# Second cross-attention: looks, splits and loads of the weight pieces in other turns, and the transfer queue without loops

## The chip, the cores and the metric

The kernel runs on one core of one Trainium2 chip. The metric is the device time in microseconds (us). The engines are TensorE (PE in the rows, with its weight loads as PEld), VectorE (DVE), ScalarE (ACT), GpSimd (POOL) and SyncE (SP), which here does nothing but wait and issue transfers.

## What is computed

Two transformer blocks on a 2048 x 512 activation: each is a cross-attention and a feed-forward part, with residual sums. Cut to the two attentions:

```python
# layer 0: 16 heads of 128 for queries, keys and values, queries and keys rms-normed
q, k = rmsnorm(x @ Wq, gq), rmsnorm(ctx @ Wk, gk);  v = ctx @ Wv
x = x + softmax(q @ k.T / sqrt(128)) @ v @ Wo
...
# layer 1, the second attention: 16 query heads share 8 key and value heads, no norms, a mask
q, k, v = ln(x) @ Wq, ctx @ Wk, ctx @ Wv
x = x + softmax(where(mask, q @ k.T / sqrt(128), -inf)) @ v @ Wo
```

There are 8 sequences (batches) of 256 rows; the context has 256 rows each. Everything is float32 outside.

## The kernel before

Float32 products are made from float16 halves: each operand is split in a high and a low half, and three matmuls replace one. So probabilities, projections and weights all pass through a "high" step on one engine (ACT or POOL) and a "low" step on DVE.

**Turns.** `attention` is called once for each layer, with names that begin with `l0x_` and `l1x_`. The 16 heads are worked on in 4 groups of 4, and in a group the 8 batches follow each other: 32 turns in a layer, numbered here as group.batch, 0.0 to 3.7. The bodies of a turn (`pe_body`, `act_body`, `dve_body`, `pool_body`, driven by `groups`) are written out for all turns. In a turn PE makes the projections, the scores and the values of the running pipeline and the output product; the body `i` finishes attention `i` and begins attention `i + 1`.

**Probabilities.** For each head, ACT takes the exponential, DVE the reciprocal of its row sum, POOL the high half, DVE the low half (L934, `halves`), SP turns both halves round with a transposing transfer (`sp_flip`, L1181, `probsT`), and PE uses the result in `pe_values` (`out<-probsT`). There are two buffers of `halves` for four heads, so POOL's high half of heads 2 and 3 waits for the transfers of heads 0 and 1. In layer 0 SP also turns the keys round (`sp_k`, L1172, `kT`), and PE's scores wait for them.

**Weights of the next group.** During group g the weights of group g + 1 are prepared from a float32 stage. They are `NP` pieces of 512 columns: 12 in layer 0, 10 in layer 1 (4 of Wq, 1 of Wk, 1 of Wv, 4 of Wo). DVE looks for the largest value of each (`look`, L373), folds these into four (L418), SP sends them through DRAM to every partition (L424, L429), and DVE works out scales in nine steps (`prepare_step`, L445 and on) that lie among its steps of a turn. Then ACT and DVE split the pieces (`split_hi`, L410; `split_lo`, L499). The slots for this are the calls `piece(0)` to `piece(4)` in `act_body` and `dve_body` (in layer 0 DVE has only the first four). `LOOK` turns are for looks, the turn `LOOK` is for the preparation, and from `SPLIT = LOOK + 1` on are the splits: two looking turns and turns 2, 3 and 4 in layer 1, three and 3, 4 to 6 in layer 0. When the splits are done SP loads the group after.

**SP's queue.** It is one list of waits and transfers in program order. In both layers most of it is in loops over batches and groups (`sp.Fori`), so the waits compare with registers. Behind each wait before a turning transfer stands `settle`, an increment of a semaphore that nobody waits for. In layer 1 all four loads of the group after stand in one place, behind the flips of the last split turn (`group_of`). In layer 0 they stand in three places (`load_behind`).

Of the kernel before, what the change touches and what calls it, by code (L numbers as in the profile page):

```python
# [16 lines left out]
B, S = 8, 256  # L17
# [6 lines left out]
NG = H // HG  # L24
# [76 lines left out]
def settle(eng, passed):  # L101


    eng.sem_inc(passed, 1)
# [229 lines left out]
def attention(nc, io, g, layer, xT, stage, s_stage, x_arrived=None, ternary=None, tail=None, begun=0, moments=None,  # L334
# [9 lines left out]
    rms = layer == 0  # L344
    KV, WK, pieces, starts = layout(layer)
    NI = NG * B
    NP = starts[4]

    LOOK, PER_LOOK, PER_SPLIT = (3, 4, 4) if rms else (2, 5, 5)
    scratch = io["tops"][layer]  # L350
    SPLIT = LOOK + 1
    SPLIT_END = SPLIT + NP // PER_SPLIT
    AHEAD = 1 if rms else 2
    with Scope(nc, f"l{layer}x") as top:
        if W is None:
# [4 lines left out]
        def load(sp, group, which=(0, 1, 2, 3)):  # L360
            load_weights(sp, io, layer, stage, s_stage, group, which)
# [14 lines left out]
        s = top  # L376
# [10 lines left out]
            mask_add = s.sb("mask_add", [P, B, S + 1])  # L387
            any_valid = s.sb("any_valid", [P, B])
        s_now = s.sem("now")
        s_passed_sp = s.sem("passed_sp")  # L390
        s_mat, s_row, s_tops, s_prep, s_whi, s_wlo = (s.sem(n) for n in ("mat", "row", "tops", "prep", "whi", "wlo"))
        s_proj, s_square, s_sum, s_var, s_root, s_gain, s_copied, s_scaled, s_pfac = (
            s.sem(n) for n in ("proj", "square", "sum", "var", "root", "gain", "copied", "scaled", "pfac"))
# [11 lines left out]
        def split_hi(act, group, par, n):  # L405

            act.wait_ge(s_prep, PREP * (group + 1))
            if group > 0:
                act.wait_ge(s_y, 2 * B * (group - 1) + 2)
            nc.scalar.activation(W[:, ds(par, 1), HI, ds(n * 512, 512)].rearrange("p a c -> p (a c)"),  # L410
                                 stage[:, ds(n * 512, 512)], ACT.Copy,
                                 scale=piece_scale[:, ds(n, 1)]).then_inc(s_whi, 1)
# [753 lines left out]
        def sp_k(sp, a, tt):  # L1166

            sp.wait_ge(s_k_lo, 2 * a + tt + 1)
            settle(sp, s_passed_sp)
            sp.wait_ge(s_score, 4 * a)  # L1170
            settle(sp, s_passed_sp)
            sp.dma_start_transpose(kT[:, tt, :, :, :].rearrange("p a h k -> p (a h) k"),  # L1172
                                   k_halves[:, tt, :, :, :].rearrange("p a h d -> p (a h d)")).then_inc(s_kflip[tt], 16)

        def sp_flip(sp, i, h):

            sp.wait_ge(s_pt_lo, 4 * i + h + 1)
            settle(sp, s_passed_sp)
            sp.wait_ge(s_att, 2 * i - 1 + h // 2)
            settle(sp, s_passed_sp)  # L1180
            sp.dma_start_transpose(probsT[:, h, :, :, :, :].rearrange("p a t k q -> p (a t k) q"),  # L1181
                                   halves[:, h % 2, :, :, :].rearrange("p a t s -> p (a t s)")).then_inc(s_flip[h], 16)

# [29 lines left out]
        def _(sp):  # L1213
            if rms:
# [4 lines left out]
                def flips(i, ahead=True):  # L1219
                    for h in range(HG):  # L1220
                        sp_flip(sp, i, h)
                    if ahead:
                        keys(i + 1)
# [10 lines left out]
                def load_behind(i, group, which):  # L1234

                    flips(i)
                    sp.wait_ge(s_wlo, NP * (group - 1) + starts[which[-1] + 1])
                    settle(sp, s_passed_sp)
                    load(sp, group, which)

                keys(1)
                sp.wait_ge(s_wlo, NP)
                load(sp, 1)
                with sp.Fori(0, NG - 2) as hg:
                    with sp.Fori(0, LOOK) as b:
                        flips(hg * B + b + 1)
                    prepared(hg * B + LOOK + 1, hg + 1)
                    flips(hg * B + SPLIT + 1)
                    for n, which in enumerate(((0,), (1, 2), (3,))):
                        load_behind(hg * B + SPLIT + 2 + n, hg + 2, which)  # L1250
                with sp.Fori(0, LOOK) as b:
                    flips((NG - 2) * B + b + 1)
                prepared((NG - 2) * B + LOOK + 1, NG - 1)
                flips((NG - 2) * B + SPLIT + 1)
# [33 lines left out]
                    sp_flip(sp, i, h)  # L1288

            def group_of(hg, more):  # L1290
                with sp.Fori(0, LOOK) as b:
                    flips(hg * B + b + 2)
                sp_row(sp, hg + 1)
                sp_tops(sp, hg + 1)
                with sp.Fori(LOOK, SPLIT_END) as b:
                    flips(hg * B + b + 2)
                if more:
                    sp.wait_ge(s_wlo, NP * (hg + 2))
                    load(sp, hg + 2)
                with sp.Fori(SPLIT_END, B) as b:  # L1300
                    flips(hg * B + b + 2)

            sp.wait_ge(s_wlo, NP)
            load(sp, 1)
            flips(1)
            with sp.Fori(0, NG - 2) as hg:
                group_of(hg, True)
            group_of(NG - 2, False)

            sp.wait_ge(s_wlo, NP * NG)  # L1310
            tail.sync(sp)
            with sp.Fori(0, B - 1) as b:
                flips((NG - 1) * B + b + 2)
            sp.wait_ge(s_stage, 64 * NG)
            for h in range(HG):
# [22 lines left out]
        def _(act):  # L1338
# [21 lines left out]
                act_body(act, i, parB, bA is not None, parA, extra)  # L1360

            def extra_split(group, b, n):
                split_hi(act, group, group % 2, (b - SPLIT) * PER_SPLIT + n)

            def extra_last(b, n):
                if b < 2 and n in (2, 4):
# [16 lines left out]
        def _(dve):  # L1383
# [38 lines left out]
                dve_body(dve, i, b, parB, bA, parA, extra, new_group, None if new_group is None else new_group % 2)  # L1422

            def extra_look(group, b, n):
                look(dve, group, b * PER_LOOK + n)

            def extra_split(group, b, n):
                piece = (b - SPLIT) * PER_SPLIT + n
                split_lo(dve, group, group % 2, piece, group * NP + piece + 1)

            def extra_last(b, n):
# [1088 lines left out]
```

## Time and profile before

| | us |
|---|---|
| median of three runs (2181.14 to 2182.73) | 2181.46 |
| the profiled execution | 2180.06 |
| its span | 2178.8 |
| PE busy in the span | 1995.8 |
| DVE busy | 1528.7 |
| ACT busy | 1134.4 |
| POOL busy | 757.2 |

The profiled execution took 1.3 us more than its span, and 1.4 us less than the median. Layer 0's attention lies at about 72 to 790 us of the span, layer 1's at 1075 to 1690. A turn is measured from the first matmul of its projections to that of the next. PE's matmuls overlap in the records, so that a turn in which PE never waits is read as busy throughout.

### The profile page before, as it was taken

To read this page: it belongs to the slowest core of one execution; us is meant where nothing else is said; L and a number is where in the kernel's file an instruction comes from. 1 tells how busy PE (TensorE), PEld (TensorE's weight loads), DVE (VectorE), ACT (ScalarE), POOL (GpSimd) and SP (SyncE) were. 2 spreads that over 40 slices of the span, in tenths; PEclk is the share of its full clock that TensorE was granted. 3 is DMA by queue.
4 is the path that set the end of the run, shared out by engine and by line. 5 is a ranking of instruction groups with operands and counts; after the bars stand their busy time and mean duration, and the time that the engine had idled before them with its cause. 6 is when DMAs were issued, how large, how long until landed. Compare 5 with 4: busy or idle time off the path is not lost. (4 is left out here: it accounts for less than half of the span.)

```text
span 2178.8 us, 37490 instructions
## 1 busy us (share of the span) xinstructions
PE 1995.8 (92%) x11876; PEld 1163.1 (53%) x11876; DVE 1528.7 (70%) x3525; ACT 1134.4 (52%) x2340; POOL 757.2 (35%) x1396
## 2 busy tenths in 40 slices
PE   2899999999999946999689999999998998999999
PEld 1455555555555522444466676667765554444444
DVE  7688788888877867999878687687667896221221
ACT  4566656656666766777635445444443686111211
POOL 1465555656555514565133333333333000000000
PEclk9899999999999977999799999999999999999999
DMA  4333443545443362000043434333433640000000
GB/s 178 97 83 88 113 73 73 117 87 83 101 114 73 74 188 92 0 0 0 16 102 59 103 63 105 55 61 59 85 59 59 150 110 27 11 10 20 3 16 19
DMA packets 368323, 153.97 MB, mean 71 GB/s; under 512 B 341986, under 2 KB 344034, under 8 KB 366626
## 3 DMA queue, kind: packets, MB, share of 16 engines
q1 hardware_dynamic: 368016, 151.99, 30.3%
q8 instruction: 81, 1.33, 0.3%
q14 instruction: 82, 0.66, 0.1%
q10 hardware_dynamic: 144, 0.00, 0.0%
HBM read 63.84 MB, written 4.21 MB: 31 GB/s over the span
## 5 line engine op out<-in xcount | busy, mean ns | idle before, releaser
L765 ACT ACTIVATE l0x_probs<-l0x_score,l0x_bias,l0x_gain_q 128x256 f32<-128x256 f32 x256 | 142.0, 564 | 163.3 <-DVE l0x_bias L900 162.8
L765 ACT ACTIVATE l1x_probs<-l1x_masked,l1x_bias 128x256 f32<-128x256 f32 x256 | 127.7, 500 | 149.5 <-DVE l1x_halves L934 89.0
L75 PE MATMUL l1x_proj<-l_xT,l1x_W 128*128 128x256 f16 x1536 | 180.5, 275 | 2.8 <-DVEq L1192 2.8
L75 PE MATMUL l0x_proj<-l_w,all_cT 128*128 128x512 f16 x768 | 179.3, 384 | 2.8 <-DVEq L1192 2.8
L1099 POOL TENSOR_SCALAR l1x_recip_up<-l1x_recip,l1x_mask_now 128x2 f32<-128x2 f32 x128 | 45.8, 358 | 383.3 <-DVE l1x_recip L915 274.2
L75 PE MATMUL l0x_out<-l_w,l0x_oT 128*128 128x512 f16 x768 | 177.3, 381 | 0.0
L75 PE MATMUL l1x_out<-l1x_W,l1x_oT 128*128 128x512 f16 x768 | 171.3, 380 | 0.0
L75 PE MATMUL l0x_proj<-l_w,l_xT 128*128 128x512 f16 x768 | 171.0, 379 | 0.0
L75 PEld LDWEIGHTS l1x_proj<-l_xT,l1x_W 128*128 128x128 f16 x1536 | 151.5, 99 | 34.9 <-issue 3.7
L934 DVE SCALAR_TENSOR_TENSOR l0x_halves<-l0x_probs,l0x_recip_up,l0x_halves 128x256 f16<-128x256 f32 x256 | 112.5, 481 | 49.1 <-POOL l0x_halves L1103 48.2
L1123 POOL TENSOR_TENSOR l0x_root<-l0x_variance,all_minus_half 128x4 f32<-128x4 f32 x128 | 137.1, 1071 | 10.7
L934 DVE SCALAR_TENSOR_TENSOR l1x_halves<-l1x_probs,l1x_recip_up,l1x_halves 128x256 f16<-128x256 f32 x256 | 116.3, 496 | 34.3 <-POOL l1x_halves L1103 34.2
L907 DVE CUSTOM_DVE_ANT_0 l1x_masked<-l1x_score,l1x_mask_now,l1x_coef_now 128x256 f32<-128x256 f32 x256 | 111.1, 480 | 33.3 <-PE l1x_score L75 31.7
L2420 DVE SCALAR_TENSOR_TENSOR f_hid<-f_up,f1t_fac,f_silu 128x512 f32<-128x512 f32 x44 | 33.0, 751 | 142.3 <-PE f_up L75 142.3
L1099 POOL TENSOR_SCALAR l0x_recip_up<-l0x_recip 128x2 f32<-128x2 f32 x128 | 31.9, 250 | 281.1 <-DVE l0x_recip L915 221.4
L1103 POOL TENSOR_SCALAR l1x_halves<-l1x_probs,l1x_recip_up 128x256 f16<-128x256 f32 x256 | 124.2, 497 | 11.9
L75 PE MATMUL f_gate<-f_xT,f_gu 128*128 (+1 forms) x528 | 122.7, 383 | 2.4 <-PEq L2110 2.4
L1103 POOL TENSOR_SCALAR l0x_halves<-l0x_probs,l0x_recip_up 128x256 f16<-128x256 f32 x256 | 119.4, 479 | 11.9
L75 PEld LDWEIGHTS l0x_proj<-l_w,l_xT 128*128 128x128 f16 x768 | 75.1, 98 | 90.6
L75 PE MATMUL f_up<-f_xT,f_gu 128*128 (+1 forms) x528 | 121.1, 379 | 0.0
L75 PEld LDWEIGHTS l1x_out<-l1x_W,l1x_oT 128*128 128x128 f16 x768 | 75.3, 98 | 84.6 <-issue 1.0
L75 PEld LDWEIGHTS l0x_proj<-l_w,all_cT 128*128 128x128 f16 x768 | 75.9, 99 | 82.7 <-issue 7.2
(263 smaller groups left out, 4420.0 us busy)
## 6 DMA issues: line engine op xcount, KB each, us to landing
mid_stage<-in_gu_idxT SPq DMA_DIRECT2D x32, 344.0 KB, 4.9
mid_stage<-in_wq SPq DMA_DIRECT2D x8, 1024.0 KB, 5.3
mid_stage<-in_wo SPq DMA_DIRECT2D x8, 1024.0 KB, 9.2
mid_stage<-in_down_idxT SPq DMA_DIRECT2D x34, 128.0 KB, 2.6
all_x<-in_x SPq DMA_DIRECT2D x4, 1024.0 KB, 15.0
l_xT<-in_out_wT SPq DMA_DIRECT2D x4, 1024.0 KB, 13.8
out_x<-all_x SPq DMA_DIRECT2D x16, 256.0 KB, 2.0
mid_stage<-in_gate_wT SPq DMA_DIRECT2D x3, 1024.0 KB, 5.3
```

Of the source, the lines that this page charges most:

```text
L75: mm = pe.matmul(out, lhs(a, k), rhs(b, k), start=first and n == 0, stop=last and n == len(passes) - 1)
L765: ins = nc.scalar.activation(probs[:, h % 2, qt, :], src, ACT.Exp, bias=bias[:, h, qt:qt + 1], scale=gain_q[:, qt, h:h + 1] if rms else -1 ...
L907: ins = nc.vector.tensor_tensor_reduce(masked[:, h % 2, qt, :], score_ps[h % 2][:, qt, :], mask_now[:, 0:S], coef_now[:, 0:1], 3.0e38, ALU ...
L934: ins = nc.vector.scalar_tensor_tensor(out=halves[:, h % 2, LO, qt, :], in0=probs[:, h % 2, qt, :], scalar=recip_up[:, h, qt:qt + 1], in1= ...
L1099: nc.gpsimd.tensor_scalar(recip_up[:, h, :], recip[:, h, :], PROB_UP if rms else mask_now[:, S:S + 1], 1.0, ALU.mult, ALU.mult).then_inc(s ...
L1103: ins = nc.gpsimd.tensor_scalar(halves[:, h % 2, HI, qt, :], probs[:, h % 2, qt, :], recip_up[:, h, qt:qt + 1], 1.0, ALU.mult, ALU.mult)
L1123: nc.gpsimd.tensor_tensor(root[:, n, :], variance[:, n, :], g.minus_half[:, 0:HG], ALU.pow).then_inc(s_root, 1)
L2420: nc.vector.scalar_tensor_tensor(out=hid[:, f % 2, :], in0=up_ps[f % 2][:, :], scalar=fac[:, 3:4], in1=silu[:, f % 2, :], op0=ALU.mult, op ...
```

## The change

- In layer 1, `LOOK, PER_LOOK, PER_SPLIT` become 3, 4, 4, as in layer 0. Looks go to turns 0 to 2, the preparation to turn 3, the splits to turns 4, 5 and 6 (4, 4 and 2 pieces). `SPLIT_END` is rounded up, as 4 does not divide 10, and the slots without a piece do nothing.
- In layer 1, SP loads Wq of the group after behind the flips in turn 6, Wk and Wv one turn later and Wo another turn later, each when the split of its own piece is done.
- In both layers SP's loops are written out, and `settle` is gone from this function.

```diff
-    LOOK, PER_LOOK, PER_SPLIT = (3, 4, 4) if rms else (2, 5, 5)
+    LOOK, PER_LOOK, PER_SPLIT = 3, 4, 4
...
-    SPLIT_END = SPLIT + NP // PER_SPLIT
+    SPLIT_END = SPLIT - (-NP // PER_SPLIT)
...
         def sp_flip(sp, i, h):
 
             sp.wait_ge(s_pt_lo, 4 * i + h + 1)
-            settle(sp, s_passed_sp)
             sp.wait_ge(s_att, 2 * i - 1 + h // 2)
-            settle(sp, s_passed_sp)
             sp.dma_start_transpose(probsT[:, h, :, :, :, :].rearrange("p a t k q -> p (a t k) q"),
...
             def group_of(hg, more):
-                with sp.Fori(0, LOOK) as b:
+                for b in range(0, LOOK):
                     flips(hg * B + b + 2)
                 sp_row(sp, hg + 1)
                 sp_tops(sp, hg + 1)
-                with sp.Fori(LOOK, SPLIT_END) as b:
+                for b in range(LOOK, SPLIT + 1):
                     flips(hg * B + b + 2)
-                if more:
-                    sp.wait_ge(s_wlo, NP * (hg + 2))
-                    load(sp, hg + 2)
-                with sp.Fori(SPLIT_END, B) as b:
-                    flips(hg * B + b + 2)
+                for n, which in enumerate(((0,), (1, 2), (3,))):
+                    flips(hg * B + SPLIT + n + 3)
+                    if more:
+                        sp.wait_ge(s_wlo, NP * (hg + 1) + starts[which[-1] + 1])
+                        load(sp, hg + 2, which)
...
             def extra_look(group, b, n):
-                look(dve, group, b * PER_LOOK + n)
+                if b * PER_LOOK + n < NP:
+                    look(dve, group, b * PER_LOOK + n)
...
             def extra_split(group, b, n):
                 piece = (b - SPLIT) * PER_SPLIT + n
+                if n >= PER_SPLIT or piece >= NP:
+                    return
                 split_lo(dve, group, group % 2, piece, group * NP + piece + 1)
```

The other edits are of the same two kinds: the rest of the `Fori` loops of this function, `settle` in `sp_k` and in `load_behind`, and the same bound in ACT's `extra_split`.

DVE's order in layer 1, where turn 0.2 begins before. `l1x_tops` are the looks, `l1x_mat_tops` the fold, `l1x_top` the first step of the preparation, `l1x_halves` the low halves.

```order
1402 L373 TENSOR_REDUCE l1x_tops<-mid_stage 128x1
1403 L934 SCALAR_TENSOR_TENSOR l1x_halves<-l1x_probs,l1x_recip_up,l1x_halves 128x256 x2
1404 L373 TENSOR_REDUCE l1x_tops<-mid_stage 128x1
1405 L418 TENSOR_REDUCE l1x_mat_tops<-l1x_tops 128x1 x4
1406 L953 SCALAR_TENSOR_TENSOR l1x_qT<-l1x_proj,l1x_qT 128x512
```

The same place one turn later in the changed kernel, where turn 0.3 begins.

```order
1430 L373 TENSOR_REDUCE l1x_tops<-mid_stage 128x1
1431 L914 RECIPROCAL l1x_recip<-l1x_rowsum 128x2
1432 L933 SCALAR_TENSOR_TENSOR l1x_halves<-l1x_probs,l1x_recip_up,l1x_halves 128x256 x2
1433 L373 TENSOR_REDUCE l1x_tops<-mid_stage 128x1
1434 L914 RECIPROCAL l1x_recip<-l1x_rowsum 128x2
1435 L966 SCALAR_TENSOR_TENSOR all_x<-l1x_out,l1x_factor,all_x 128x512
1436 L933 SCALAR_TENSOR_TENSOR l1x_halves<-l1x_probs,l1x_recip_up,l1x_halves 128x256 x2
1437 L966 SCALAR_TENSOR_TENSOR all_x<-l1x_out,l1x_factor,all_x 128x512
1438 L933 SCALAR_TENSOR_TENSOR l1x_halves<-l1x_probs,l1x_recip_up,l1x_halves 128x256 x2
1439 L417 TENSOR_REDUCE l1x_mat_tops<-l1x_tops 128x1 x4
1440 L952 SCALAR_TENSOR_TENSOR l1x_qT<-l1x_proj,l1x_qT 128x512
```

The fold now follows the last low half at once; before, looks lay between and behind these. In the turns 0.0 and 0.1 the changed order still has five looks each, as before, and two in 0.2: twelve for ten pieces, since `piece(4)` takes a piece which the next turn looks at again.

SP's order in layer 1 before, from the fold's transfers of a group to the loads and the flips behind them (the row L1181 stands four times in each loop, with a register row between).

```order
217 L424 DMA tops<-l1x_mat_tops 128x4
218 L428 REGISTER_ALU
219 L429 DMA l1x_all_tops<-tops 128x512
220 L1295 UNCONDITIONAL_BRANCH
221 L1295 ISA
222 L1179 ISA
223 L1181 DMA_TRANSPOSE l1x_probsT<-l1x_halves 128x8x128
```

```order
232 L1298 REGISTER_ALU
233 L326 ISA
234 L326 DMA mid_stage<-in_wq 128x4x512
235 L326 ISA
236 L326 DMA mid_stage<-in_wk 128x2x256
237 L326 DMA mid_stage<-in_wv 128x2x256
238 L329 ISA
239 L329 DMA mid_stage<-in_wo 128x4x512
```

And in the changed kernel.

```order
138 L428 DMA l1x_all_tops<-tops 128x512
139 L1176 DMA_TRANSPOSE l1x_probsT<-l1x_halves 128x8x128 x12
140 L326 DMA mid_stage<-in_wq 128x4x512
141 L1176 DMA_TRANSPOSE l1x_probsT<-l1x_halves 128x8x128 x4
142 L326 DMA mid_stage<-in_wk 128x2x256
143 L326 DMA mid_stage<-in_wv 128x2x256
144 L1176 DMA_TRANSPOSE l1x_probsT<-l1x_halves 128x8x128 x4
145 L329 DMA mid_stage<-in_wo 128x4x512
146 L1176 DMA_TRANSPOSE l1x_probsT<-l1x_halves 128x8x128 x12
```

The register and branch rows are gone, and each load stands alone right behind the fourth flip of a turn. The order of PE's matmuls is the same in both kernels.

## Rows read from the trace of the kernel before

**Rows 1.** The page, parts 1 to 3: busy time, 40 slices, instruction queues.

```profile
PE 1995.8 (92%) x11876; PEld 1163.1 (53%) x11876; DVE 1528.7 (70%) x3525; ACT 1134.4 (52%) x2340; POOL 757.2 (35%) x1396
...
PE   2899999999999946999689999999998998999999
...
q8 instruction: 81, 1.33, 0.3%
q14 instruction: 82, 0.66, 0.1%
```

**Rows 2.** Windows by turn, layer 1: length, busy PE, PEld, DVE, ACT, POOL.

```profile
1134.80:1153.05 18.25, 18.25 (x134) 12.92 (x133) 15.51 (x51) 6.75 (x20) 6.22 (x14) 1.00 0.32 59
1153.05:1172.91 19.86, 18.57 (x134) 12.77 (x133) 14.89 (x44) 10.66 (x29) 6.75 (x14) 1.00 0.35 67
1172.91:1210.64 37.73, 36.81 (x265) 25.68 (x264) 30.09 (x81) 19.45 (x53) 12.93 (x28) 1.00 0.51 126
1228.89:1248.57 19.68, 18.42 (x134) 12.85 (x132) 12.44 (x36) 7.84 (x23) 6.22 (x14) 1.00 0.28 55
1453.62:1473.21 19.59, 18.57 (x133) 12.76 (x132) 14.71 (x43) 10.95 (x29) 5.96 (x14) 1.00 0.35 68
1473.21:1510.09 36.88, 36.83 (x266) 25.69 (x265) 30.06 (x80) 19.14 (x51) 13.36 (x28) 1.00 0.30 58
```

**Rows 3.** Window of 29 turns, 0.1 to 3.5, of layer 1.

```profile
1116.55:1657.61 541.06, 531.97 (x3830) 373.30 (x3828) 405.27 (x1156) 240.74 (x669) 182.79 (x406) 1.00 0.36 71
```

**Rows 4.** PE's waits, 1116 to 1690 us: total, times, longest.

```profile
PE l1x_out L75 <- DMA l1x_probsT<-l1x_halves: 15.3, 14, 4.1
```

**Rows 5.** Timeline (start, duration, wait before) of DVE, turn 0.1.

```profile
1130.86 0.86 DVE L934 SCALAR_TENSOR_TENSOR l1x_halves<-l1x_probs,l1x_recip_up,l1x_halves 128x256 f16<-128x256 f32 x2
```

**Rows 6.** Timeline, 1144 to 1156 us, the preparation (turn 0.2).

```profile
1147.12 1.08 DVE L445 TENSOR_REDUCE l1x_top<-l1x_all_tops 128x4 f32<-128x512 f32 x1 [0.78 <-DMA l1x_all_tops<-tops]
...
1151.04 0.86 DVE L934 SCALAR_TENSOR_TENSOR l1x_halves<-l1x_probs,l1x_recip_up,l1x_halves 128x256 f16<-128x256 f32 x2
...
1152.13 3.33 SPq L1181 DMA_TRANSPOSE l1x_probsT<-l1x_halves  x2
```

**Rows 7.** Timeline of SP, 1141 to 1144 us: last flip, fold's two transfers.

```profile
1139.79 1.23 SPq L1181 DMA_TRANSPOSE l1x_probsT<-l1x_halves  x1
1141.33 0.35 SPq L424 DMA_DIRECT2D tops<-l1x_mat_tops  x1
1143.01 0.33 SPq L429 DMA_DIRECT2D l1x_all_tops<-tops  x1
```

**Rows 8.** DMA issues over the span: times, median us to landing.

```profile
l1x_probsT<-l1x_halves SPq DMA_TRANSPOSE x128, 3.1
```

**Rows 9.** DMA, 1233.9 to 1238.8 us (turn 0.7): queue, then us to landing.

```profile
q8 instruction: 1, 0.02, 1.1%
...
l1x_probsT<-l1x_halves SPq DMA_TRANSPOSE x1, 4.8
```

**Rows 10.** Windows, layer 0: 29 turns, and one turn without a wait.

```profile
107.08:752.93 645.85, 633.31 (x3714) 363.91 (x3712) 522.03 (x1121) 414.86 (x975) 369.35 (x669) 1.00 0.42 90
463.01:484.79 21.78, 21.78 (x131) 12.49 (x128) 18.35 (x39) 13.22 (x32) 12.69 (x23) 1.00 0.47 73
```

**Rows 11.** PE's waits, 80 to 790 us (layer 0).

```profile
PE l0x_score L75 <- DMA l0x_kT<-l0x_k_halves: 11.0, 15, 1.1
```

**Rows 12.** Timeline of SP, 430 to 434 us, two key transfers, in a loop.

```profile
431.49 2.73 SPq L1172 DMA_TRANSPOSE l0x_kT<-l0x_k_halves  x2
```

**Rows 13.** Timeline of SP, 654 to 656 us, the same, written out.

```profile
654.27 2.65 SPq L1172 DMA_TRANSPOSE l0x_kT<-l0x_k_halves  x2
```

**Rows 14.** The line of settle: its records on SP.

```profile
L104 SPq EVENT_SEMAPHORE  x646: 17/17/6828, 72.0 to 1680.7; - x162
```

**Rows 15.** DMA, 206.5 to 212 us, a load issued behind turning transfers.

```profile
mid_stage<-in_wq SPq DMA_DIRECT2D x1, 1024.0 KB, 5.1
l0x_kT<-l0x_k_halves SPq DMA_TRANSPOSE x2, 2.7
```

More of the change, by code:

```diff
@@ L389, in attention @@
         s_now = s.sem("now")
-        s_passed_sp = s.sem("passed_sp")
         s_mat, s_row, s_tops, s_prep, s_whi, s_wlo = (s.sem(n) for n in ("mat", "row", "tops", "prep", "whi", "wlo"))
@@ L1177, in sp_flip @@
             sp.wait_ge(s_pt_lo, 4 * i + h + 1)
-            settle(sp, s_passed_sp)
             sp.wait_ge(s_att, 2 * i - 1 + h // 2)
-            settle(sp, s_passed_sp)
             sp.dma_start_transpose(probsT[:, h, :, :, :, :].rearrange("p a t k q -> p (a t k) q"),
@@ L1237, in load_behind @@
                     sp.wait_ge(s_wlo, NP * (group - 1) + starts[which[-1] + 1])
-                    settle(sp, s_passed_sp)
                     load(sp, group, which)
@@ L1243, in _ @@
                 load(sp, 1)
-                with sp.Fori(0, NG - 2) as hg:
-                    with sp.Fori(0, LOOK) as b:
+                for hg in range(0, NG - 2):
+                    for b in range(0, LOOK):
                         flips(hg * B + b + 1)
@@ L1250, in _ @@
                         load_behind(hg * B + SPLIT + 2 + n, hg + 2, which)
-                with sp.Fori(0, LOOK) as b:
+                for b in range(0, LOOK):
                     flips((NG - 2) * B + b + 1)
@@ L1290, in group_of @@
             def group_of(hg, more):
-                with sp.Fori(0, LOOK) as b:
+                for b in range(0, LOOK):
                     flips(hg * B + b + 2)
@@ L1305, in _ @@
             flips(1)
-            with sp.Fori(0, NG - 2) as hg:
+            for hg in range(0, NG - 2):
                 group_of(hg, True)
@@ L1311, in _ @@
             tail.sync(sp)
-            with sp.Fori(0, B - 1) as b:
+            for b in range(0, B - 1):
                 flips((NG - 1) * B + b + 2)
@@ L1362, in extra_split @@
             def extra_split(group, b, n):
-                split_hi(act, group, group % 2, (b - SPLIT) * PER_SPLIT + n)
+                if (b - SPLIT) * PER_SPLIT + n < NP:
+                    split_hi(act, group, group % 2, (b - SPLIT) * PER_SPLIT + n)
             def extra_last(b, n):
```

## Prediction

> **What bounds the kernel now.** The page first [rows 1]: PE is busy for 1995.8 of 2178.8 us, and nine tenths or more in most slices of the two attentions, while no other engine passes 70%. So the reader looks for the places where PE stands still, not for shorter work. Next the windows by turn [rows 2]. In layer 1 a turn in which nothing is late takes 18.25 us, all PE. Over 29 turns the window is 541.06 us [rows 3]; 29 x 18.25 is 529.25, so 11.8 us is all that lateness costs there. PE's waits name the one releaser [rows 4]: the transfers that turn the probabilities, 15.3 us in 14 waits, the last two of which lie in the ending turn, outside the window. Three kinds of late turns can be told apart.
>
> - The turn behind the preparation: 19.86 us in 0.3 and 19.59 in 2.3 [rows 2], 1.6 and 1.3 too long. The third, turn 1.3, lies between these; together about 4.5.
> - The two turns behind splits: 37.73 us for 0.4 and 0.5, 36.88 for 2.4 and 2.5 [rows 2], 1.23 and 0.38 over two clean ones. With group 1 between these, about 2.4.
> - The rest, about 4.9, lies in turns where nothing was added, such as 0.7 with 19.68 us [rows 2]. There a transfer landed 4.8 us after its issue, where the median of 128 is 3.1 [rows 8], and in the same stretch one packet of PE's own instructions (q8, 0.02 MB) went through the same DMA engines [rows 9]. It comes once in a turn or so, 81 times in all [rows 1], and costs something only when it falls on the end of a turning transfer that PE waits for.
>
> Layer 0 has the same bound: a clean turn is 21.78 us, 29 turns are 645.85, so 14.2 us is lost [rows 10], and PE waits 15 times for the turned keys, 11.0 us [rows 11]. The stages behind the attentions are not touched.
>
> How late may a flip be? In turn 0.1 the low half of head 0 ends at 1130.86 + 0.86 = 1131.72, 3.08 ahead of the next turn's start at 1134.80 [rows 2, 5]. Behind the preparation it ends at 1151.90, only 1.15 ahead of 1153.05 [rows 2, 6]: 1.93 later. The turn lost 1.61, so the slack before PE feels a late flip is about 0.3 us.
>
> **The change part by part.**
>
> *Looks.* One takes 0.68 us, and the five in turns 0 and 1 cost nothing: turn 0.2, which carries the last of them, is 18.25 us with 15.51 of DVE [rows 2]. The changed order puts five again in 0.0 and 0.1 and two in 0.2, so two more in each of three groups, 4.1 us of DVE in all, at places that are covered by the same idle time. I take 0; if that cover were gone, they would cost at most their own 4.1.
>
> *Preparation.* Its nine steps move from turn 2 to turn 3, the same steps at the same places, so the loss moves with it to turn 0.4, 1.4 and 2.4. But it gets smaller. DVE waits 0.78 us for the folded values [rows 6] before a reduction of 1.08 us. SP could send them when its last flip was out, at 1139.79 + 1.23 = 1141.02, and sent them at 1141.33 [rows 7]: 0.31 us of branch and register work, which goes. No look stands before the fold now, so SP stays the limit, and the wait of 0.78 covers the whole 0.31. Gain 0.31 x 3 = 0.9.
>
> *Splits.* Before, five pieces in each of two turns, now 4, 4 and 2. The four that lie ahead of the exponential of head 3 on ACT are the same four; the fifth lay behind it and cost nothing. So two turns of a group keep their loss, and the third, with two pieces, I take as clean. Bounds: 0 gain, or the whole 2.4. I take 0, since the removed piece is the harmless one.
>
> *Waits of a flip.* The trace does not show a flip without `settle`. It shows 646 records of it on SP [rows 14], two for each of 320 turning transfers and six more. In a loop, the distance of two key transfers is 2.73 - 1.23 = 1.50 us [rows 12], written out it is 2.65 - 1.23 = 1.42 [rows 13]. Of the 1.42, 1.23 is the transfer's own issue and 0.19 the two waits with their increments. In layer 1, the low half that ends at 1151.90 is answered at 1152.13 [rows 6], 0.23 later. So without loops and `settle` a flip can gain between 0 and 0.23 us. I take one of two steps away: 0.07 for a flip, 0.15 where a register step goes too.
>
> *Where that counts, layer 1.* The chain to a late PE goes over two flips, since POOL's high half of head 3 needs the buffer that head 1's transfer reads. So a turn that is late by DVE's work gains 0.14: three preparing turns (0.4) and six split turns (0.8). The ends of the pipeline, where PE waits for every flip, give 0.3. Turns with a hit by q8 give nothing, since the packet stands at PE's place in its program and the landing waits for it. Layer 1: 0.9 + 0.4 + 0.8 + 0.3 = 2.4.
>
> *Layer 0.* Each of the 15 waits for keys [rows 11] follows two key transfers in a row: 0.15 at the first and 0.15 at the second, if SP is the limit as in [rows 12], 0.07 if DVE's second half is. Taking 0.2, 3.0 us. Bounds 15 x 0.07 = 1.0, and 15 x 0.3 = 4.5.
>
> *Loads.* The stage is loaded in three parts, each right behind head 3's flip, which has 0.3 us of slack. The same was done in layer 0 behind two key transfers: they landed in 2.7 us, the value of most [rows 15], and the load of 1 MB took 5.1. So 0 for six places. Wo is the last, behind the fourth flip of turn 1.0 (and 2.0), so at about 1141.02 - 1134.80 = 6.2 us of the turn [rows 2, 7]; with 5.1 us it is there at 11.3. The first look stands behind head 0's low half, which ends 3.08 before the turn does [rows 5], at 15.2. DVE does not wait.
>
> *Code.* SP's written-out queue is some 640 records, and the queues for instructions move 1.33 MB in 81 packets for PE and 0.66 MB in 82 for the others [rows 1]. At the size of PE's, 1.33 MB for twice 11876 instructions, 56 bytes each, this is 36 KB, four or five packets more at most. I take 0.3 us for what they hit.
>
> Weighed against this, the Trainium skill (DMA: Bandwidth & Descriptors, "Anatomy of one DMA — SWDGE (gpsimd) path") says that a transfer's fixed cost is mostly the confirmation of the last byte, with about 50 ns of dispatch; by that rule, taking instructions from ahead of a transfer would give 0.05 for each, and the sum below would be near 2.5 us. In [rows 12, 13] the steps between two issues are 0.27 and 0.19 and not 0.05, so I stay with the rows.
>
> Sum: 2.4 + 3.0 - 0.3 = 5.1 us. Against the profiled execution 2180.06 - 5.1 = 2175.0; the median is 1.4 higher, so 2176.4.
>
> **The rivals.**
>
> *A. The issue gets no shorter, or lateness is set elsewhere.* The wait on SP may take the same time as one instruction less would have given, and many key transfers in layer 0 may be held by a q8 packet whose place is PE's. Then only the preparation's 0.9 and a few tenths stay: a gain of 0.5 to 2.5, 2180.0 in the middle. For it: 81 packets, and 4.9 us lost to them in layer 1 alone. Against: [rows 12, 13] show that SP is itself the limit between key transfers.
>
> *B. The loads hit the flips (slower).* A load's packets share the 16 DMA engines with head 3's flip ahead of it, which lands only 3.1 us after its issue. If that landing grew by as much as the packet in turn 0.7 made it grow, 1.7 us, of which 0.3 is slack, each of six places would cost 1.4, together 8.4, against a gain of 5.1: 3.3 us slower, 2184.8; it decides from 0.85 + 0.3 us a place on. Against: [rows 15].
>
> *C. The change does not do what it says.* It says three batches of looks; the order shows 5, 5 and 2 with two pieces looked at twice, in each group. If two looks were on the path after all (their turn is the one ahead of the preparation), 4.1 us come back and 2180.5 is left.
>
> *D. Better than forecast.* Splits spread thinner save their whole 2.4, of which 0.8 is counted above, and a flip that is issued earlier slips ahead of the q8 packet in a turn like 0.7, 1.4 us: 5.1 + 1.6 + 1.4 = 8.1, 2173.4.
>
> **How the numbers follow.** Forecast (gain 3.5 to 7): 0.50. A: 0.28. B: 0.06. C: 0.06. D: 0.10. The predicted time is that of the forecast, 2176.4. The range takes in D with some of layer 0's upper bound, and A and C up to gains of 0.7, and leaves out B: 2172.6 to 2180.8. A measurement of this kernel can tell 0.2%, 4.4 us, from no change; that border lies at 2177.1, inside the forecast's own range: of its 0.50 I count 0.38 beyond the border, with D 0.48 faster. Slower needs more than B's middle, 0.04. The rest, 0.48, is within.
>
> **What would show it.** Right: key transfers in layer 0 at distances of 1.35 or less, the flip 0.16 behind the low half or less, PE's wait for keys down from 11.0 to about 8; in layer 1 turn 0.3 at 18.25 and 0.4 at about 19.4, the wait of 0.78 at about 0.45, turns 0.5 and 0.6 a little long, 0.7 still late by its packet. Wrong: turn 0.4 at 19.9 or more, a landing of head 3's flip over 3.5 in turns 0.6, 0.7 or 1.0, a wait of DVE for the stage in turn 1.0 or 2.0, and SP's issues at the old distances.

## The result and the profile after

The changed kernel takes 2170.41 us in the median (2169.58 to 2172.01), the kernel before 2181.43 on the same chip: a ratio of 0.9947, with an interval of 0.9935 to 0.9959. It is faster by 11.0 us by the medians, and 11.6 by the ratio, where 5.1 were forecast, and 2170.4 lies below the range.

The page after, parts 1 to 3, against [rows 1]:

```profile
span 2169.7 us, 36710 instructions
...
PE 1991.5 (92%) x11876; PEld 1161.7 (54%) x11876; DVE 1529.6 (70%) x3531; ACT 1134.5 (52%) x2340; POOL 765.8 (35%) x1396
...
q8 instruction: 81, 1.33, 0.3%
q14 instruction: 80, 0.66, 0.1%
```

PE has the same 11876 matmuls, and the packets of instructions (q8, q14) are no more than before: the written-out queue costs none. The span is 9.1 us shorter. The same windows as [rows 3, 10] (length, then busy time of PE, PEld, DVE, ACT and POOL) say where:

```profile
1111.46:1648.54 537.08, 531.17 (x3829) 373.65 (x3828) 407.65 (x1162) 240.24 (x669) 186.88 (x406) 1.00 0.38 72
```

```profile
107.62:747.38 639.76, 632.89 (x3714) 364.01 (x3712) 520.79 (x1121) 415.64 (x975) 372.67 (x669) 1.00 0.43 91
```

Layer 1's 29 turns went from 541.06 to 537.08, layer 0's from 645.85 to 639.76: 4.0 and 6.1 us, against 2.4 and 3.0 forecast. Of layer 1's 4.0, the three turns behind the preparation give 1.3, the turns behind splits take 0.7 back (turn 1.6, which was late before, is one of them now), and 3.4 lie in turns where nothing was added (0.7, 1.2, 1.6, 1.7 and 3.2 before, 0.7 alone now). (The stretches ahead of the two windows are together 1.0 us longer, which no run here explains.) PE's waits for the two kinds of transposed tiles, in the windows of [rows 4, 11]:

```profile
PE l1x_out L75 <- DMA l1x_probsT<-l1x_halves: 12.1, 12, 4.1
```

```profile
PE l0x_score L75 <- DMA l0x_kT<-l0x_k_halves: 5.7, 8, 1.1
```

The wait for keys fell from 11.0 us in 15 times to 5.7 in 8. Next the turns of layer 1's first group, against [rows 2]; they are 0.1 to 0.6, with 0.4 (the fourth line) behind the preparation and 0.5 and 0.6 behind splits:

```profile
1111.46:1129.71 18.25, 18.25 (x134) 12.92 (x132) 15.27 (x41) 7.61 (x23) 6.29 (x14) 1.00 0.30 58
1129.71:1147.96 18.25, 18.25 (x134) 12.91 (x132) 15.27 (x41) 7.61 (x23) 6.29 (x14) 1.00 0.31 59
1147.96:1166.21 18.25, 18.25 (x134) 12.92 (x132) 14.15 (x50) 6.79 (x20) 6.24 (x14) 1.00 0.34 63
1166.21:1185.28 19.07, 18.41 (x133) 12.84 (x132) 14.46 (x43) 10.61 (x28) 6.77 (x14) 1.00 0.35 66
1185.28:1203.92 18.64, 18.42 (x134) 12.87 (x133) 14.98 (x41) 10.18 (x28) 7.28 (x14) 1.00 0.30 58
1203.92:1222.56 18.64, 18.40 (x133) 12.84 (x132) 14.97 (x41) 8.94 (x26) 7.36 (x14) 1.00 0.48 114
```

The last view is the timeline, and it shows the cause. Of the preparing turn (start, duration), against [rows 6]:

```profile
1159.80 1.08 DVE L444 TENSOR_REDUCE l1x_top<-l1x_all_tops 128x4 f32<-128x512 f32 x1 [0.30 <-DMA l1x_all_tops<-tops]
...
1163.72 0.85 DVE L933 SCALAR_TENSOR_TENSOR l1x_halves<-l1x_probs,l1x_recip_up,l1x_halves 128x256 f16<-128x256 f32 x2
...
1164.60 3.40 SPq L1176 DMA_TRANSPOSE l1x_probsT<-l1x_halves  x2
```

The low half ends at 1163.72 + 0.85 = 1164.57, and SP's transfer starts at 1164.60: 0.03 us behind it, where it was 0.23. All 128 flips of each layer stand at 0.03 in the median, for each of the four heads; before it was 0.23 for head 0 and 0.16 for the others. Two key transfers in a row, against [rows 12, 13], are about 2.58 - 1.23 = 1.35 apart, where they were 1.50 and 1.42:

```profile
649.23 2.58 SPq L1169 DMA_TRANSPOSE l0x_kT<-l0x_k_halves  x2
```

SP's own records in the two traces give the reason. Before, two records of 17 ns stood ahead of the transfer: an increment that carries the wait for the low half, and an increment that carries the other wait (for a buffer that had been read long before). At the flip of [rows 6] they start at 1151.92 and 1152.07, with a register step between them in the loop, and the transfer at 1152.13 waits for nothing. Now the other wait is an instruction of its own ahead, and the transfer itself carries the wait for the low half. So nothing at all stands between the event and the transfer.

### The profile page after: what moved, and what is told of

It reads as the page before. It is cut to its first block and busy times, and to the rows that moved or that the text cites. A ratio compares the mean times of both kernels' runs of the same rounds, so it can differ in the third digit from the quotient of the medians.

```text
span 2169.7 us, 36710 instructions
## 1 busy us (share of the span) xinstructions
PE 1991.5 (92%) x11876; PEld 1161.7 (54%) x11876; DVE 1529.6 (70%) x3531; ACT 1134.5 (52%) x2340; POOL 765.8 (35%) x1396
```

## The experiments

All are edits of the changed kernel, except the first; the last stands on the one ahead of it. "Lag" is the time from the end of a low half to SP's transfer, the median of a layer's 128 flips.

**The plan alone.** Before, with the changed batches, splits and loads; loops and `settle` stay.

```
-    LOOK, PER_LOOK, PER_SPLIT = (3, 4, 4) if rms else (2, 5, 5)
+    LOOK, PER_LOOK, PER_SPLIT = 3, 4, 4
...
+                for n, which in enumerate(((0,), (1, 2), (3,))):
+                    flips(hg * B + SPLIT + n + 3)
...
```

> The kernel before with layer 1's new plan alone (looks, preparation and splits in the new turns, loads in three places); SP's loops and the increments behind the waits stay. Theory (the gain is the shorter way from a low half to its flip): flips still 0.24 and 0.16 us behind the low half, layer 0 unchanged, 2179 to 2181 us. Rival (the new plan carries layer 1's part, some 4 us): 2177 us or less.

Measured: 2182.32, ratio 1.0005 (0.9996 to 1.0014). The plan and the three loads give nothing that these runs can tell; the theory had named 2179 to 2181.

**Settle back.** The changed kernel, written out, with the increments in both layers.

```
             sp.wait_ge(s_pt_lo, 4 * i + h + 1)
+            settle(sp, s_passed_sp)
             sp.wait_ge(s_att, 2 * i - 1 + h // 2)
+            settle(sp, s_passed_sp)
```

> The changed kernel with the increment behind each wait of a flip and a key transfer put back in both layers; the queue stays written out and the plan is the new one. Theory: every flip is 0.16 us behind its low half again instead of 0.03, which costs 6 to 8 us of the 11: 2176 to 2179 us. Rival (writing the loops out and the new plan are the gain): 2170 to 2172 us.

Measured: 2182.12, ratio 0.9997 (0.9988 to 1.0006). Lag 0.16 for all heads. The whole gain is gone, more than the theory's 6 to 8 us: everything that the change gives comes with these increments' removal, and writing out the loops gives nothing by itself (though it takes head 0's lag from 0.23 to 0.16). Of this kernel, the low half of the preparing turn and its answer:

```profile
1169.92 0.85 DVE L934 SCALAR_TENSOR_TENSOR l1x_halves<-l1x_probs,l1x_recip_up,l1x_halves 128x256 f16<-128x256 f32 x2
...
1170.93 3.39 SPq L1181 DMA_TRANSPOSE l1x_probsT<-l1x_halves  x2
```

1170.93 - (1169.92 + 0.85) = 0.16. Loops without `settle`, the fourth corner, weren't tried: in a loop the transfer would have to carry a wait against a register.

**The old plan, the rest changed.**

```
-    LOOK, PER_LOOK, PER_SPLIT = 3, 4, 4
+    LOOK, PER_LOOK, PER_SPLIT = (3, 4, 4) if rms else (2, 5, 5)
...
-                for n, which in enumerate(((0,), (1, 2), (3,))):
...
```

> The changed kernel with layer 1's old plan (five looks in two turns, preparation in turn 2, five splits in two turns, all loads in one place); the queue is written out and without increments. Theory: flips at 0.03 us, so nearly the whole gain stays: 2170.5 to 2172.5 us. Rival (the plan carries layer 1's 4 us): 2174 us or more.

Measured: 2170.48, ratio 0.9946 (0.9932 to 0.9959), as the changed kernel. So the plan gives nothing that these runs can tell with a short lag either.

**The two waits swapped**, so that the late one is the instruction of its own and the transfer carries the other.

```
-            sp.wait_ge(s_pt_lo, 4 * i + h + 1)
             sp.wait_ge(s_att, 2 * i - 1 + h // 2)
+            sp.wait_ge(s_pt_lo, 4 * i + h + 1)
```

> The changed kernel with the two waits of each flip and key transfer written in the other order, so that the wait for the low half is an instruction of its own and the transfer carries the wait that has long been fulfilled. The number of instructions stays. Theory: what counts is that the late wait sits on the transfer itself; with the order turned the flip comes 0.09 to 0.10 us behind the low half and about half of the settle cost comes back: 2173 to 2175 us. Rival (only the number of SP's instructions counts): 0.03 us and 2170.4 us as in the changed kernel.

Measured: 2173.57, ratio 0.9959 (0.9946 to 0.9973); lag 0.07, of which the timeline shows 1164.31 - (1163.38 + 0.85) = 0.08:

```profile
1163.38 0.85 DVE L933 SCALAR_TENSOR_TENSOR l1x_halves<-l1x_probs,l1x_recip_up,l1x_halves 128x256 f16<-128x256 f32 x2
1164.31 1.24 SPq L1176 DMA_TRANSPOSE l1x_probsT<-l1x_halves  x1
```

The same instructions in another order of waits: 0.05 us more of lag, and some 2.7 us of time (0.0012 of 2181.4; the two intervals overlap, so this step alone would not be settled). In the trace the late wait is a record of 17 ns ahead of the transfer, and the transfer carries the other.

**Settle in layer 0 only, and in layer 1 only.**

```
+            if rms:
+                settle(sp, s_passed_sp)
```

> The changed kernel with the two increments put back ahead of each turning transfer of layer 0 only (192 key and flip transfers); layer 1 as changed. Theory: layer 0's share of the gain goes and nothing else. Its 29 turns came down by 6.1 us (645.85 to 639.76) in the changed kernel, and put back in both layers they stood at 13.4 us of excess against 8.1: so 5 to 6 us back, 2175 to 2176.5, with layer 1's 29 turns at 537 and layer 0's at 645. Rival, that the layers are not additive because the packets of instructions fall elsewhere with each change: then layer 1's 29 turns move too, by over 1.5 us, and the time is outside 2174 to 2178.

> The changed kernel with the increments put back in layer 1 only. Theory: layer 1's share goes. With them in both layers layer 1's 29 turns cost 4.8 us more than changed (12.6 of excess against 7.8), and the ends of the pipeline a few tenths: 2175 to 2176, layer 0's 29 turns at 640, the low half of a flip answered in layer 1 after 0.16 us and in layer 0 after 0.03. The two kernels with one layer each should add up to the 11.7 us that both layers cost together. Rival: not additive, a sum of under 9 or over 14.

Measured: 0.9975 (0.9966 to 0.9984) with layer 0's, 0.9971 (0.9961 to 0.9982) with layer 1's. Against 0.9947 these are 6.1 and 5.2 us, together 11.3, and both at once cost 10.9 (0.9997): the layers add up. The lags are as expected, 0.16 in the one layer and 0.03 in the other. In the first, layer 0's 29 turns stand 13.2 us over clean ones, and 8.1 in the changed kernel. The second's profile does not show its loss in layer 1 (its turns are 7.1 over clean ones, 7.8 in the changed kernel); its median does, and in that profile DVE waits for a fold once, 0.3 us, where with the increments in both layers it waits three times, 2.4 us in all. In the profiles of the other kernels of this document (the last two aside), layer 1's 29 turns stand 5.8 to 8.0 us over clean ones at a lag of 0.03, and 11.5 to 12.6 at 0.16; layer 0's stand 8.1 to 10.3 and 13.2 to 15.5 over. So one profile is good to a microsecond or two, this one of layer 1 is further off, and the sum of the layers is settled by the medians.

**The increments put ahead of the late wait.** As many instructions as with `settle`, none between the late event and the transfer.

```
-            sp.wait_ge(s_pt_lo, 4 * i + h + 1)
             sp.wait_ge(s_att, 2 * i - 1 + h // 2)
+            settle(sp, s_passed_sp)
+            settle(sp, s_passed_sp)
+            sp.wait_ge(s_pt_lo, 4 * i + h + 1)
```

> The changed kernel with the same two increments per transfer, but both put ahead of the wait that comes last, between the other wait and it: as many instructions as before the change, none of them between the last wait and the transfer. Theory (it is the distance from the late event to the transfer that costs): lag 0.03 us as changed, 2170.5, within 1 us of the changed kernel; where two key transfers follow each other and queue work is the limit a tenth may come back, so at most 2172.5. Rival (the increments themselves cost, by SP's time or by the number of instructions that are fetched): the lag would not matter and the time is 2180 to 2182.

Measured: 2169.58, ratio 0.9946 (0.9933 to 0.9958), with a lag of 0.03:

```profile
1163.98 0.86 DVE L934 SCALAR_TENSOR_TENSOR l1x_halves<-l1x_probs,l1x_recip_up,l1x_halves 128x256 f16<-128x256 f32 x2
...
1164.87 1.24 SPq L1181 DMA_TRANSPOSE l1x_probsT<-l1x_halves  x1
```

The rival falls: it is not the number of instructions, nor SP's own time, but what stands behind the last wait. Here key transfers are again 2.64 - 1.23 = 1.41 apart, as with `settle`, and that costs nothing that these runs can tell (0.06 to 0.08 us more at the 14 places where one key transfer follows the other at once would be about 1 us, below what these intervals tell):

```profile
650.76 2.64 SPq L1172 DMA_TRANSPOSE l0x_kT<-l0x_k_halves  x2
```

**Four increments**, three of them behind the second wait.

```
             sp.wait_ge(s_pt_lo, 4 * i + h + 1)
+            settle(sp, s_passed_sp)
             sp.wait_ge(s_att, 2 * i - 1 + h // 2)
+            settle(sp, s_passed_sp)
+            settle(sp, s_passed_sp)
+            settle(sp, s_passed_sp)
```

> The changed kernel with four increments per transfer, one between the two waits and three behind the second, so that the distance from the low half to the transfer is about 0.29 us instead of 0.03 (it was 0.16 with two). Theory: the time follows this distance. 11.7 us for the first 0.13 us is 0.9 us for each hundredth, as long as flips are late at the same number of places, and more places become late as the slack of 0.3 us goes: 2192 at least. Rival (the cost saturates, since only the places that were already late pay): 15 late keys of layer 0 and some 12 late turns of layer 1 at 0.13 or 0.26 each, 4 to 7 us more, 2186 to 2189.

Measured: 2190.4 beside 2179.41, ratio 1.0051 (1.0038 to 1.0064), 2192.5 at the common 2181.4; the lag is 1176.80 - (1175.66 + 0.86) = 0.28.

```profile
1175.66 0.86 DVE L934 SCALAR_TENSOR_TENSOR l1x_halves<-l1x_probs,l1x_recip_up,l1x_halves 128x256 f16<-128x256 f32 x2
...
1176.80 3.38 SPq L1185 DMA_TRANSPOSE l1x_probsT<-l1x_halves  x2
```

PE's wait for keys with `settle` back, and in this kernel, in the window of [rows 11]:

```profile
PE l0x_score L75 <- DMA l0x_kT<-l0x_k_halves: 9.7, 14, 1.2
```

```profile
PE l0x_score L75 <- DMA l0x_kT<-l0x_k_halves: 16.0, 21, 1.5
```

Four lags in one row, against the kernel before: 0.03 gives -11.6 us, 0.07 -8.9, 0.16 -0.7, 0.28 +11.1. From the second on this is close to 1 us of time for each hundredth of lag. The number of instructions between the event and the transfer is 0, 1, 2 and 4 in these kernels, so each costs 0.05 to 0.07 us. The rival's 4 to 7 us more are refuted, with its way of counting places.

**What is left of the late turns.** The prediction gave two reasons for them, and each was tried by moving the work. First the fold's wait of DVE: steps 0 and 1 of the preparation behind the first reciprocal and the second low half of the attention's output.

```
-                    prepare(0)
                     dve_recip(dve, a, 0)
-                prepare(1)
                 if B_:
                     dve_attention(dve, i, 1)
+                prepare(0)
+                prepare(1)
```

> The changed kernel with the first two steps of layer 1's preparation put behind the first reciprocal and the second half of the attention's output on VectorE, so that VectorE does not stand at the fold while SP's two small transfers are on their way. Theory of the preparation (turns 0.4, 1.4 and 2.4 are late because VectorE waits 0.3 to 0.8 us for the folded values and does 1.1 to 2.4 us of work ahead of the low half of head 0): the order of the same steps takes the wait away, the three turns lose 0.83 + 1.38 + 0.98 us now and would lose at most half: 1.5 to 3 us faster, 2167.5 to 2169. Rival: the nine steps' own work is what makes the low half of head 0 late, then the turns stay where they are, within 0.5 us of the changed kernel.

Then ACT's part of the splits: two pieces and one ahead of head 3's exponential, the fourth behind it.

```
-                for n in range(3):
+                for n in range(2):
                     piece(n)
                 if A:
                     act_exp(act, a, 2, parA)
-                piece(3)
+                piece(2)
                 if A:
                     act_exp(act, a, 3, parA)
+                piece(3)
                 piece(4)
```

> The changed kernel with the ScalarE halves of the split moved in layer 1: two pieces instead of three ahead of head 2's exponential, one instead of one between it and head 3's, the fourth behind head 3's. So three pieces and not four are ahead of head 3. Theory, the prediction's (the pieces ahead of head 3's exponential make its flip late): the six split turns lose 0.38 us each now, 2.3 together, and a piece less takes more than that away: those turns at 18.25, the kernel 2 to 2.5 us faster. Rival: VectorE takes the split's second half in the same place ahead of head 3's low half and would now wait for the fourth piece there; then the turns stay late or get later.

> Both of the above in one kernel. Theory: they act on different turns, so they add: 3.5 to 5.5 us under the changed kernel, 2165 to 2167, and 0.7% or more under the kernel before. Rival: packets of PE's instructions fall in the same turns and hide it; then the time is within 1 us of the better of the two.

Measured in this order: 2168.81, 2170.68 and 2171.33, ratios 0.9941 (0.9926 to 0.9957), 0.9954 (0.9939 to 0.9969) and 0.9945 (0.9928 to 0.9962): none differs from the changed kernel beyond the intervals, and the 3.5 to 5.5 us of both together did not come. Turn 0.4 of the first and turn 0.5 of the second are as late as they were (19.07 and 18.64):

```profile
1164.67:1183.81 19.14, 18.41 (x133) 12.85 (x132) 14.47 (x43) 10.61 (x28) 6.79 (x14) 1.00 0.35 66
```

```profile
1185.56:1204.16 18.60, 18.41 (x133) 12.85 (x132) 14.98 (x41) 10.17 (x28) 7.24 (x14) 1.00 0.30 58
```

Both reasons fall: the wait for the fold is gone from the first kernel, and its turns stay (the rival there, the steps' own work, is taken up in the last run); with a piece less ahead of head 3's exponential the second kernel's turns stay too. What the rows of the changed kernel's late turns have, and clean turns don't, is more of POOL: 7.28 and 7.36 us in the turns 0.5 and 0.6, 6.29 in turns 0.1 and 0.2. The timeline of the changed kernel, at head 3's high half in turn 0.6:

```profile
1206.64 0.36 POOL L1098 TENSOR_SCALAR l1x_recip_up<-l1x_recip,l1x_mask_now 128x2 f32<-128x2 f32 x1 [1.26 <-DMA l1x_probsT<-l1x_halves]
...
1207.10 1.44 POOL L1102 TENSOR_SCALAR l1x_halves<-l1x_probs,l1x_recip_up 128x256 f16<-128x256 f32 x2
1207.45 0.74 DVE L498 SCALAR_TENSOR_TENSOR l1x_W<-mid_stage,l1x_piece_scale,l1x_W 128x512 f16<-128x512 f32 x1
...
1208.57 1.02 DVE L933 SCALAR_TENSOR_TENSOR l1x_halves<-l1x_probs,l1x_recip_up,l1x_halves 128x256 f16<-128x256 f32 x2 [0.38 <-POOL l1x_halves L1102]
```

Head 3's high half takes 1.44 us here and 0.93 in other turns: beside it runs DVE's part of a split, which reads two operands from SBUF (`mid_stage` and `l1x_W`). Of the 32 high halves of head 3, five take 1.44 and the others 0.93. The five are in split turns, of which there are six; the sixth, 1.6, was late by a packet already. A high half is two instructions of 0.48 us. In this trace twelve of POOL's 256 start while such a piece runs, five of head 3 and seven of head 1, and these twelve are the ones of about 1 us; none of the others is over 0.64.

**Head 3's low half first.** In layer 1, DVE's fourth piece goes behind it.

```
-                piece = (b - SPLIT) * PER_SPLIT + n
-                if n >= PER_SPLIT or piece >= NP:
+                piece = (b - SPLIT) * PER_SPLIT + min(n, 3)
+                if n == (3 if not rms else 4) or piece >= NP:
...
```

> The changed kernel with one thing moved: in the split turns of layer 1 VectorE takes the low half of head 3 first and the fourth piece's second half behind it. Where it stood, that piece ran beside GpSimd's high half of head 3, and the same two GpSimd instructions took 1.44 us there and 0.93 in a turn without it (1208.54 - 1207.10 and 1133.38 - 1132.45); moving ScalarE's part of the splits, as tried before, left the turns at 18.63. New theory (VectorE's piece, which reads two operands from SBUF, holds GpSimd back for 0.51 us): the high half takes 0.93, head 3's low half starts 0.5 us earlier, more than the 0.38 that the turn is late, and turns 0.5, 0.6, 1.5, 1.6, 2.5 and 2.6 take 18.25: 2.3 us less, 2167.5 to 2168.5. Rival: the projections' low halves behind it on VectorE (qT and kT) now stand behind the piece and make PE wait for them, 0.2 us or more a turn: no gain, the wait changes its name.

Measured: 2167.17, ratio 0.9931 (0.9915 to 0.9947). The high half takes 0.94 and turns 0.5 and 0.6 are clean, as are 1.5, 2.5 and 2.6; only the sixth split turn, 1.6, is still 1.48 late, by its packet:

```profile
1207.01 0.94 POOL L1102 TENSOR_SCALAR l1x_halves<-l1x_probs,l1x_recip_up 128x256 f16<-128x256 f32 x2
1207.98 1.02 DVE L933 SCALAR_TENSOR_TENSOR l1x_halves<-l1x_probs,l1x_recip_up,l1x_halves 128x256 f16<-128x256 f32 x2 [0.54 <-POOL l1x_halves L1102]
```

```profile
1185.57:1203.82 18.25, 18.25 (x133) 12.92 (x132) 15.08 (x41) 10.06 (x28) 6.78 (x14) 1.00 0.31 59
1203.82:1222.07 18.25, 18.25 (x133) 12.91 (x132) 15.08 (x41) 8.83 (x26) 6.89 (x14) 1.00 0.48 116
```

The time of the whole does not differ from the changed kernel's beyond the intervals (2.3 us were expected and 3.5 is the difference of the ratios); the turns do, five of six. Head 1's high half still takes 1.46 in both rows' turns, and they are clean: so it is the hold-up of head 3's that costs time. The piece itself is a small part: it ended at 1208.19, 0.38 ahead of head 3's low half, which now starts 0.50 earlier behind the same instruction of POOL. The Trainium skill (SBUF — State Buffer, "Who interferes with whom") says that a VectorE instruction with two SBUF inputs contends with a GpSimd instruction that reads SBUF, and that the later one waits for the whole of the other. These rows agree, to about 0.1 us: the second of POOL's two instructions, which starts while the piece runs, would have to wait until 1207.45 + 0.74 = 1208.19, and with its own 0.48 behind that it would end at 1208.67, where 1208.54 was measured.

**The preparation behind head 1's low half**, on top of that: steps 0 and 1 behind it, 2 to 4 around head 2's, 5 to 8 behind head 3's.

```
-                    prepare(0)
...
                     dve_low(dve, a, 1)
+                    prepare(0)
+                    prepare(1)
...
                     dve_low(dve, a, 3)
+                prepare(5)
+                prepare(6)
+                prepare(7)
+                prepare(8)
...
```

> The kernel of the run before (low half of head 3 first), and all nine steps of layer 1's preparation put behind the low half of head 1, into stretches where VectorE stood idle (0.97 us ahead of the reciprocal of head 2, 0.27 and 0.65 us ahead of the low halves of heads 2 and 3 in the turn of the preparation). Theory (the preparation costs its turn because its own 3 us of steps stand ahead of head 0's low half, 1.44 us late, and not by the wait for the fold, which a run has shown): turns 0.4, 1.4 and 2.4 lose 3.2 us now, and would lose under 1: with the run before 4 to 5 us under the changed kernel, 2165 to 2167, 0.7% under the kernel before. Rival: the steps make the low half of head 3 late instead, or the first piece of the next turn waits for them on ScalarE: then the three turns keep 0.5 us or more each.

Measured: 2163.68, ratio 0.9917 (0.9903 to 0.9932), 18.1 us under the kernel before and 6.5 under the changed kernel, where 4 to 5 were expected; the best of these kernels. In the profiled execution, the fastest of six, turn 0.4 is clean, as are 1.4 and 2.4, and the 29 turns cost 530.18 - 529.25 = 0.9 us of lateness, where the changed kernel had 7.8 and the kernel before 11.8:

```profile
1162.01:1180.26 18.25, 18.25 (x133) 12.91 (x132) 15.67 (x52) 9.71 (x26) 6.79 (x14) 1.00 0.31 59
1107.26:1637.44 530.18, 529.59 (x3829) 374.41 (x3828) 410.75 (x1162) 239.14 (x669) 181.13 (x406) 1.00 0.38 73
```

## Why the prediction was wrong

The direction was right, and so was what is on the path: SP's answer to the low half, in both layers. The size was not, by more than half. Step by step:

- *Waits of a flip* is the first of two steps that failed. It took "one of two steps away: 0.07 for a flip, 0.15 where a register step goes too". Measured are 0.13 for every flip (0.16 with `settle` back, 0.03 changed), and the register step, which makes this 0.20 at head 0, is worth nothing that can be told: the kernel without it but with `settle` measures 0.9997. The choice went wrong by what was thought to be left: a wait was expected to stay between the event and the transfer, as an instruction. None stays, since the transfer carries it.
- *Where that counts*, with *Layer 0*, is the second, and the larger. The prediction's own counts gave 0.4 + 0.8 + 0.3 + 3.0 = 4.5 us for the shorter flips. With 0.13 for 0.07 they give, in layer 1, 9 x 0.26 + 0.3 x 0.13 / 0.07 = 2.9, and in layer 0 15 x 0.20 = 3.0 as before (0.13 at the first key, 0.07 of distance to the second): 5.9 in all. Measured are 5.2 and 6.1 by the kernels with `settle` in one layer, and 10.9 in both. So the lag's size makes up 1.4 of what was missed, and 5.0 lie in the number and the price of the places. As an estimate, 10.9 / 0.13 is 84 lags, where the counts have some 50. In layer 0 PE's waits for keys show a part: 9.7 us in 14 times with `settle` back, 5.7 in 8 without, 0.29 for each of the 14 and not 0.20. In layer 1 it is not the split turns: 2.5 and 2.6, where no packet falls, are 0.51 late each with `settle` back, 0.37 and 0.38 without, which is one lag and not the two that were counted. Which places make the rest stays open, since single profiles differ by as much.
- *The limit between key transfers.* The prediction took SP's distance for layer 0's bound, and weighed the Trainium skill's 50 ns of dispatch (DMA: Bandwidth & Descriptors, "Anatomy of one DMA — SWDGE (gpsimd) path") against it. With the distance at 1.41 and the lag at 0.03 the gain is the same within the intervals, so it was the lag that counted. That section of the Trainium skill is on transfers which GpSimd issues, and SP issues these. The nearest rows here are the 0.03 from event to transfer where nothing stands between, and the 0.05 that one more wait adds; an increment with its wait costs (0.16 - 0.03) / 2 = 0.07. The sum by that figure, 2.5, was further off than the forecast.
- *Looks*, *Loads*, *Code*: taken as 0, 0 and 0.3. The plan alone and the old plan both measure 0, and q8 and q14 have 81 and 80 packets where 81 and 82 were. Right, and the 0.3 was not needed. DVE waited for no load in turns 1.0 and 2.0.
- *Preparation.* The turns moved as said: 0.3 is 18.25 and 0.4 is 19.07, where 19.4 was named. The wait for the fold is 0.30 where 0.45 was named, but over the three groups it fell by 0.4 us only (1.9 to 1.5), and that gave nothing: with the steps in an order without this wait the turn stays, and the new plan alone gains nothing. The 0.9 was a gain that did not exist; the cost was the steps' own work ahead of head 0's low half, as the last run shows.
- *Splits.* "The four that lie ahead of the exponential of head 3 on ACT" were not the cause. It is DVE's piece beside POOL's high half. That the third turn, with two pieces, is clean of its own accord was right: 1.7 and 2.7 take 18.25, and 0.7 is late by a packet.
- *Turns with a hit by q8* "give nothing". Turn 0.7 is late as said: from 1227.4 to 1232.6 one packet of q8 and a landing of 4.8, as in [rows 9].

```profile
q8 instruction: 1, 0.02, 1.1%
...
l1x_probsT<-l1x_halves SPq DMA_TRANSPOSE x1, 4.8
```

This is a hit by chance, though. Turn 0.7 is clean in the profiles of all other kernels here, and turn 3.2, which was 1.52 late before, is clean even with `settle` back. So some 1.5 us of layer 1's 4.0 above are not shown to be the lag's. Turn 1.6 is late in every kernel, by 0.7 to 1.6 us, behind head 1's flip of turn 1.5, which a packet makes land after 3.8 to 4.8 us each time. In the last kernel it is the only one of 29 turns with a loss, though flips of six other turns land after 3.8 us or more beside a packet. So a packet costs only where the transfer had no slack left; how much of that slack a shorter lag gives stays open.

- *The rivals.* A (the issue gets no shorter) is refuted by the lag. B: the loads stand behind head 3's flip in turns 0.6, 0.7, 1.0, 1.6, 1.7 and 2.0, and these land after 3.05 to 3.11 us but for the hit in 0.7, where the same flip with the same load takes 3.05 with `settle` back; and the loads' three places measure 0. C: two pieces are looked at twice in each group, and cost nothing. D came nearest, for a reason that it did not name.

## What to carry to other kernels

Look at what stands between the event that comes last and the instruction that it releases, and put the wait that comes last directly on that instruction: here four ways to place two waits and up to four increments are 22.7 us apart. Two increments ahead of that wait cost nothing that can be told, the same two behind it cost 10.9 us, by estimate 84 times their own 0.13. And where work "in idle time" makes a turn late, compare the durations of all engines in a late and a clean turn before naming the cause: the one that grew was not the one that got the work.

## What was not expected

- A wait carried by the transfer itself is answered in 0.03 us; one instruction for it makes 0.07, two (each an increment with its wait) 0.16, and two more increments 0.28.
- The time follows the lag steeper than the number of late turns would have it: 0.12 more of lag than with `settle` costs 11.8 us. Some 6.3 of them show in PE's waits for keys, 16.0 us in 21 times where it was 9.7 in 14; the rest is not located.
- DVE's instruction with two operands in SBUF holds up a POOL instruction that starts while it runs by 0.51 us (1.44 against 0.93 for the two), on SBUF tiles that have nothing to do with each other. The other way about it is there too: three of the 40 pieces in the changed kernel start while a POOL instruction has 0.28 us or more left, and take 0.81 to 0.91 us where the others take 0.74 to 0.75.
